# Routed up products and logits taken from the centred x1, deviation folded into the router's weights

**Profile.** One profiled execution on the slowest core, in us unless ns is written; L12 is line 12 of the kernel. 1 busy time (PEld: TensorE's weight loads), 2 busy tenths in 40 slices (PEclk: granted clock), 3 DMA queues, 4 the chain that ended last, 5 costly groups with the idle time before them and its releaser, 6 DMA issues.

```text
span 41.1 us, 750 instructions; the slowest of 8 cores (39.9 to 41.1 us)
## 1 busy us (share of the span) xinstructions
PE 34.1 (83%) x273; PEld 23.9 (58%) x273; DVE 22.3 (54%) x64; ACT 16.9 (41%) x53; POOL 10.0 (24%) x19
## 2 busy tenths in 40 slices
PE   2999999699929889559999979999999299499700
PEld 1332412345615266349676759899998299399500
DVE  0005220270499804999894242229898899984200
ACT  0850021000079997799874102579971043000000
POOL 4700500860000050000005005200190019990000
PEclk9999999999999999999999999999999999999999
DMA  0079829989989999600000000000000000000001
GB/s 0 0 260 223 60 37 232 314 288 373 347 279 330 330 322 356 220 17 16 0 0 0 0 0 0 0 0 16 0 8 0 0 0 0 0 0 0 0 19 44
DMA packets 1443, 4.21 MB, mean 102 GB/s; under 512 B 160, under 2 KB 1056, under 8 KB 1056
## 3 DMA queue, kind: packets, MB, share of 16 engines
q1 hardware_dynamic: 1296, 3.97, 33.6%
q10 hardware_dynamic: 144, 0.20, 1.4%
HBM read 4.10 MB, written 0.07 MB: 101 GB/s over the span
## 4 chain that ended last, share of the span: by engine, by line
PE 56%; DVE 26%; ACT 7%; issue 5%; DVEq 0%
PE s_ps L327 13%; PE o_ps L448 7%; PE o_ps L316 7%; ACT prob L482 7%; PE t_ps L288 5%; PE s_ps L274 5%; PE t_ps L431 5%; DVE minus_top L566 5%; DVE hid L633 4%; PE s_ps L261 4%; PE t_ps L332 3%; DVE gmask L661 3%; DVE probT L572 1%; DVE gw_sb L640 1%; PE t_ps L338 1%
## 5 line engine op out<-in xcount | busy, mean ns | idle before, releaser
L482 ACT ACTIVATE prob<-s_ps,minus_top 128x256 f32<-128x256 f32 x16 | 7.4, 482 | 5.9 <-DVE minus_top L566 5.8
L566 DVE TENSOR_REDUCE minus_top<-s_ps 128x2 f32<-128x512 f32 x8 | 5.1, 683 | 3.4 <-PE s_ps L274 3.4
L288 PE MATMUL t_ps<-q_in,prob 128*128 128x128 f32 x30 | 5.2, 288 | 1.7 <-DVE probT L572 0.9
L327 PE MATMUL s_ps<-const-bfloat16-1.0 128*32 128x512 bf16 x13 | 5.5, 594 | 0.8 <-PEq L737 0.8
L288 PEld LDWEIGHTS t_ps<-q_in,prob 128*128 128x128 f32 x30 | 3.1, 141 | 3.7 <-ACT prob L482 1.6
L448 PE MATMUL o_ps<-wd_sb,hid 128*128 128x128 f32 x34 | 4.5, 281 | 0.5 <-DVE hid L633 0.5
L407 PE MATMUL s_ps<-x2T,wg_sb 128*128 128x128 f32 x34 | 4.5, 277 | 0.0
L448 PEld LDWEIGHTS o_ps<-wd_sb,hid 128*128 128x128 f32 x34 | 4.0, 191 | 0.8 <-DVE hid L633 0.7
L407 PEld LDWEIGHTS s_ps<-x2T,wg_sb 128*128 128x128 f32 x34 | 4.1, 192 | 0.0
L254 POOL TENSOR_TENSOR gw_sb<-gate,wb 128x256 f32<-128x256 f32 (+1 forms) x3 | 3.3, 1118 | 2.9 <-ACT wb L535 2.9
L327 PEld LDWEIGHTS s_ps<-const-bfloat16-1.0 128*32 128x32 bf16 x13 | 1.6, 137 | 3.9 <-issue 3.9
(11 more groups left out here) (104 smaller groups left out, 43.8 us busy)
## 6 DMA issues: line engine op xcount, KB each, us to landing
wg_sb<-in_wgT SPq DMA_DIRECT2D x1, 1088.0 KB, 9.2
wu_sb<-in_wuT SPq DMA_DIRECT2D x1, 1088.0 KB, 11.9
wd_sb<-in_wdT SPq DMA_DIRECT2D x1, 1088.0 KB, 14.5
k_in<-in_kpack ACTq DMA_DIRECT2D x1, 192.0 KB, 3.1
v_in<-in_vpack SPq DMA_DIRECT2D x1, 144.0 KB, 5.7
q_in<-in_qpack SPq DMA_DIRECT2D x1, 130.0 KB, 2.9
mask_sb<-in_mask SPq DMA_DIRECT2D x1, 128.0 KB, 5.6
row_sb<-in_rows SPq DMA_DIRECT2D x1, 80.0 KB, 5.7
```

What stands on the lines that cost most here:

```text
L288: last = nc.tensor.transpose(t_place(u, i)[:, c, :], prob[:, u, i, c * P:(c + 1) * P], ident)
L327: nc.tensor.matmul(bank[0:ROWS, :], ones[:, 0:ROWS], ones, start=True, stop=True, skip_group_check=True)
L482: nc.scalar.activation(prob[:, u, i, :], s_place(u, i), ACT.Exp, bias=minus_top[:, h:h + 1], accum_out=z[:, h:h + 1]).then_inc(p_ready, 1)
L566: nc.vector.tensor_reduce(minus_top[:, UH * u:UH * (u + 1)], s_bank(u).rearrange("q (i k) -> q i k", k=S), AX.X, ALU.max, negate=True).the ...
```

**Old kernel.**

| what | us |
|---|---|
| median of 3 runs | 42.71 (42.67 to 42.72) |
| profiled execution, its own time | 42.95 |
| its span, slowest core (core 1) | 41.1 |
| spans of the other cores | 39.9 to 40.8 |
| TensorE (PE) busy | 34.1 (83%) |
| VectorE (DVE) busy | 22.3 (54%) |
| ScalarE (ACT) busy | 16.9 (41%) |
| GpSimd (POOL) busy | 10.0 (24%) |

**Reference program.**

```python
# per batch b: x (256 x 128), ctx (256 x 128); 16 heads of 8
x = x + cross_attention(layernorm(x), ctx, ctx, mask)      # softmax, w_o, b_o
h = layernorm(x)                                            # (x - mean) / sqrt(var + 1e-5)
# router, 32 experts in 4 groups of 8
scores = sigmoid(h @ gate_w.T)
choice = scores + gate_bias
# keep the 2 groups with the largest sum of their top 2, then the top 8 experts
w = scores[top8] / (sum(scores[top8]) + 1e-20) * 2.5
# every expert: 64 hidden units; shared expert: 128
routed = sum over top8 of w * (silu(h @ wg_e.T) * (h @ wu_e.T)) @ wd_e.T
shared = (silu(h @ wg_s.T) * (h @ wu_s.T)) @ wd_s.T
x = x + routed + shared
```

**Change tried.** The logits and the up products of all routed groups are taken from x1cT. The logits get the deviation as the scale of the exponential (minus_rstd2, one value per row); the routed up products get it through the router's weights, with the factor 2.5 (scaled_rstd2). x2T feeds only the gate products and the shared up product. Projection and x1cT products change places, and ScalarE copies x1cT. VectorE adds EPS in place of GpSimd. The group mask becomes one instruction. The spread weights are read by VectorE from PSUM in the products of all routed groups; GpSimd forms only gate times up of group 3. Gate banks are a ring of two; up products have banks of their own.

```diff
# GpSimd
             pool.wait_ge(var_ready, 2)
-            nc.gpsimd.tensor_scalar(vareps2, mean_var2[:, 1:2], EPS, None, ALU.add)
             nc.gpsimd.tensor_tensor(rstd2, vareps2, minus_half, ALU.pow)
...
-            gw_sb[1] = gate[1] * up_sb;  for k in 3..5: gw_sb[k] = gate[k] * wb
+            pool.wait_ge(gate_ready, POOL_GROUP + 1)      # POOL_GROUP = 3
+            nc.gpsimd.tensor_tensor(gw_sb[:, 3, :], gate[:, 3, :], up_sb[:, :], ALU.mult).then_inc(pool_gu_ready, 1)
# TensorE
+            matmul(m_ps[:, 0:D], oT, wo).then_inc(proj_done, 1)
             pe.wait_ge(wo_centred_ready, 1)
-            matmul(s_ps[:, 3, 0:P], wo_centred, oT).then_inc(x1cT_ps, 1)
-            matmul(m_ps[:, 0:D], oT, wo).then_inc(proj_done, 1)
+            matmul(x1cT_place, wo_centred, oT).then_inc(x1cT_ps, 1)
...
-                nc.tensor.matmul(m_ps[:, 0:E], x2T[:, :], gw, start=True, stop=True).then_inc(logit_ready, 1)
+                nc.tensor.matmul(logit_place, x1cT[:, :], gw, start=True, stop=True).then_inc(logit_ready, 1)
...
-                if k >= FFN_RING:                          # 3
-                    pe.wait_ge(gate_ready, k - FFN_RING + 1)
+                if k >= GATE_RING:                         # 2
+                    pe.wait_ge(gate_ready, k - GATE_RING + 1)
...
-            order: up 1, up 2 (deviation turned inside), logits, gate 0, up 0, gate 1 2 3,
-                   up 3, gate 4, up 4 (weights turned inside), gate 5, down 0, up 5, down 1..5
+            logits()
+            up_product(1)
+            turn_deviations()
+            for k in range(2, NFG):
+                up_product(k)
+            pe.wait_ge(x2T_ready, 1)
+            gate_product(0)
+            up_product(0)
+            gate_product(1)
+            gate_product(2)
+            spread_weights()
+            for k in range(3, NFG):
+                gate_product(k)
+            for k in range(NFG):
+                down(k)
# ScalarE
+            nc.scalar.activation(x1cT[:, :], x1cT_place, ACT.Copy).then_inc(x1cT_ready, 1)
...
-            nc.scalar.activation(rstd2T[:, :], o_ps[:, 0:P], ACT.Copy)
-            nc.scalar.activation(eneg[:, :], m_ps[:, 0:E], ACT.Exp, scale=-1.0).then_inc(eneg_ready, 1)
+            act.wait_ge(minus_rstd2_ready, 1)
+            nc.scalar.activation(eneg[:, :], logit_place, ACT.Exp, scale=minus_rstd2[:, :]).then_inc(eneg_ready, 1)
+            nc.scalar.activation(tiny[:, :], ones[:, 0:1], ACT.Silu)
...
-                    nc.scalar.activation(wb[:, :], m_ps[:, 0:P], ACT.Copy).then_inc(wb_ready, 1)
# VectorE
-            nc.vector.tensor_copy(x1cT[:, :], s_ps[:, 3, 0:P]).then_inc(x1cT_ready, 1)
...
+            nc.vector.tensor_scalar(vareps2[:, :], mean_var2[:, 1:2], EPS, None, ALU.add).then_inc(var_ready, 1)
+            dve.wait_ge(rstd_ready, 2)
+            nc.vector.tensor_scalar(minus_rstd2[:, :], rstd2[:, :], -1.0, None, ALU.mult).then_inc(minus_rstd2_ready, 1)
+            scaled = nc.vector.tensor_scalar(scaled_rstd2[:, :], rstd2[:, :], ROUTED_SCALING, None, ALU.mult)
             nc.vector.tensor_tensor(x2T[:, :], x1cT[:, :], rstd2T_place, ALU.mult).then_inc(x2T_ready, 1)
...
-            by_up(hid, gate[:, 0, :], 0, hid_ready)
-            link(nc.vector.tensor_scalar(gmask[:, :], gleft[:, 0:NG], TAKEN, None, ALU.is_equal))
-            link(nc.vector.tensor_tensor(cmask, choice, gmask.broadcast, ALU.mult))
+            link(nc.vector.scalar_tensor_tensor(out=cmask, in0=gleft.broadcast, scalar=TAKEN, in1=choice,
+                                                op0=ALU.is_equal, op1=ALU.mult))
...
-            early_wb = m_ps * rstd2T;  hid[1], hid[2] = gw_sb * early_wb;  hid[k] = up * gw_sb[k] for k in 3..5
+            by_up(hid, 0, hid_ready)
+            by_up(gw_sb, 1, gu_ready)
+            by_up(gw_sb, 2, gu_ready)
+            dve.wait_ge(wb_ps, 1)
+            dve.wait_ge(gu_ready, 2)
+            by_weights(1)                                  # hid[k] = gw_sb[k] * wb_place (PSUM)
+            by_weights(2)
+            dve.wait_ge(pool_gu_ready, 1)
+            by_weights(3)
+            for k in range(4, NFG):
+                by_up(gw_sb, k, gu_ready)
+                by_weights(k)
```

More of the change, by code:

```diff
@@ L42 @@
 NFG = len(FFN_GROUPS)
-EARLY = (1, 2)
-FFN_RING = 3
+GATE_RING = 2
+POOL_GROUP = 3
 MASKED = -float(2**100)
@@ L113, in build @@
         x1, x1cT = sb("x1", [P, D]), sb("x1cT", [P, P])
-        rstd2T, x2T = sb("rstd2T", [P, P]), sb("x2T", [P, P])
+        x2T = sb("x2T", [P, P])
+        minus_rstd2, scaled_rstd2 = sb("minus_rstd2", [P, 1]), sb("scaled_rstd2", [P, 1])
         stats2, mean_var2, rstd2 = sb("stats2", [P, 6]), sb("mean_var2", [P, 2]), sb("rstd2", [P, 1])
@@ L119, in build @@
         gbest, gtake, gleft = sb("gbest", [P, 8]), sb("gtake", [P, 8]), sb("gleft", [P, 10])
-        gmask, cmask = sb("gmask", [P, NG]), sb("cmask", [P, E])
+        cmask = sb("cmask", [P, E])
         ebest, eleft = sb("ebest", [P, 8]), sb("eleft", [P, E])
         wsel, wsum, winv, wfin = sb("wsel", [P, E]), sb("wsum", [P, 1]), sb("winv", [P, 1]), sb("wfin", [P, E, IT])
-        wb, early_wb = sb("wb", [P, P]), sb("early_wb", [P, P])
         gate = sb("gate", [P, NFG, 4 * P])
@@ L141, in build @@
         dve_step = sem("dve_step")
-        var_ready, vareps2_ready, rstd_ready = sem("var_ready"), sem("vareps2_ready"), sem("rstd_ready")
+        stats2_ready = sem("stats2_ready")
+        var_ready, rstd_ready = sem("var_ready"), sem("rstd_ready")
         xn_ready, xnT_ps, xnT_ready = sem("xn_ready"), sem("xnT_ps"), sem("xnT_ready")
@@ L157, in build @@
         x1cT_ps, x1cT_ready = sem("x1cT_ps"), sem("x1cT_ready")
-        rstd2T_ps, rstd2T_ready = sem("rstd2T_ps"), sem("rstd2T_ready")
-        x2T_ready, early_wb_ready = sem("x2T_ready"), sem("early_wb_ready")
+        rstd2T_ps, minus_rstd2_ready = sem("rstd2T_ps"), sem("minus_rstd2_ready")
+        x2T_ready = sem("x2T_ready")
         logit_ready, eneg_ready, wfin_ready = sem("logit_ready"), sem("eneg_ready"), sem("wfin_ready")
         g_ready, u_ready, gate_ready = sem("g_ready"), sem("u_ready"), sem("gate_ready")
-        up_copied, pool_gu_ready, gu_ready, gw_ready, hid_ready, wb_ps, wb_ready = sem("up_copied"), sem("pool_gu_ready"), sem("gu_ready"), sem("gw_ready"), sem("hid_ready"), sem("wb_ps"), sem("wb_ready")
+        up_copied, gu_ready, pool_gu_ready = sem("up_copied"), sem("gu_ready"), sem("pool_gu_ready")
+        hid_ready, wb_ps = sem("hid_ready"), sem("wb_ps")
         down_done, y_ready, stored = sem("down_done"), sem("y_ready"), sem("stored")
@@ L171, in build, with g_place, u_place @@
         xnT_place, q_place = t_ps[:, 1, 0:P], t_ps[:, 1, P:2 * P]
[L173 to L180, removed]
+        x1cT_place, logit_place = t_ps[:, 0, 0:P], t_ps[:, 1, 0:E]
+        rstd2T_place, wb_place = o_ps[:, 0:P], m_ps[:, 0:P]
+        UP_ORDER = (1, 2, 3, 4, 5, 0)
+        def g_place(k):
+            return t_ps[:, k % GATE_RING, 0:FFN_GROUPS[k][1] * P]
+        def u_place(k):
+            if k == 0:
+                return o_ps[:, 2 * P:3 * P]
+            first, count = FFN_GROUPS[k]
+            return s_ps[:, first // 4, first % 4 * P:(first % 4 + count) * P]
         def t_bank(u):
@@ L241, in _ @@
             pool.wait_ge(var_ready, 2)
-            nc.gpsimd.tensor_scalar(vareps2[:, :], mean_var2[:, 1:2], EPS, None, ALU.add).then_inc(vareps2_ready, 1)
-            pool.wait_ge(vareps2_ready, 1)
             nc.gpsimd.tensor_tensor(rstd2[:, :], vareps2[:, :], minus_half[:, :], ALU.pow).then_inc(rstd_ready, 1)
             pool.wait_ge(up_copied, 1)
[L247 to L256, removed]
+            pool.wait_ge(gate_ready, POOL_GROUP + 1)
+            nc.gpsimd.tensor_tensor(gw_sb[:, POOL_GROUP, :], gate[:, POOL_GROUP, :], up_sb[:, :], ALU.mult).then_inc(pool_gu_ready, 1)
         @block.tensor
@@ L383, in _ @@
             pe.wait_ge(xb_centred_ready, 1)
-            nc.tensor.matmul(s_ps[:, 3, 0:P], xb_centred[:, :], ident, start=True, stop=False)
+            nc.tensor.matmul(x1cT_place, xb_centred[:, :], ident, start=True, stop=False)
             pe.wait_ge(oT_ready, 1)
+            nc.tensor.matmul(m_ps[:, 0:D], oT[:, :], wo, start=False, stop=True).then_inc(proj_done, 1)
             pe.wait_ge(wo_centred_ready, 1)
-            nc.tensor.matmul(s_ps[:, 3, 0:P], wo_centred[:, :], oT[:, :], start=False, stop=True).then_inc(x1cT_ps, 1)
-            nc.tensor.matmul(m_ps[:, 0:D], oT[:, :], wo, start=False, stop=True).then_inc(proj_done, 1)
+            nc.tensor.matmul(x1cT_place, wo_centred[:, :], oT[:, :], start=False, stop=True).then_inc(x1cT_ps, 1)
             def turn_deviations():
                 pe.wait_ge(rstd_ready, 2)
-                nc.tensor.transpose(o_ps[:, 0:P], rstd2[:, :].broadcast_to([P, P]), ident).then_inc(rstd2T_ps, 1)
+                nc.tensor.transpose(rstd2T_place, rstd2[:, :].broadcast_to([P, P]), ident).then_inc(rstd2T_ps, 1)
             def logits():
-                pe.wait_ge(x2T_ready, 1)
```

(111 more changed lines are left out.)

**Forecast.** TensorE was taken as the bound: 12.1 us of passes, 0.2 start slip, 0.3 logits and transposes, 0.2 ring; 24.65 + 12.8 gives the residual add at 37.5 us, 1.35 us earlier. Forecast 41.35 us, range 41.0 to 41.85.

**Outcome.** Change in run time: -3.8%.

| | before | after |
|---|---|---|
| median | 42.70 us (42.67 to 42.72, 4 runs) | 41.04 us (40.90 to 41.15, 4 runs) |
| profiled execution | 42.95 us | 40.95 us |
| its span, slowest core | 41.1 us (core 1) | 39.2 us (core 5) |

The ratio of the times is 0.9622 (0.9594 to 0.9650): faster by 1.66 us.

The account below looks back on a forecast made before the run.

Parts of the forecast that it names:

- The routing starts earlier: VectorE's routing chain after the exponential of the logits: starts at about 26.65 us, 0.8 us earlier.
- The mask step: In VectorE's routing chain: took 1.09 us because GpSimd's product ran beside it; goes, with that product now after the routing.
- The weights come about 2 us earlier: End of VectorE's routing chain: the spread weights should be ready about 2 us earlier.
- TensorE becomes the bound: TensorE's stream up to the residual add: 102 passes at 0.118 us take 12.1 us; residual add at 37.5 us.
- The small terms: Additions to TensorE's 102 passes: logits and two transposes 0.3 us, the ring of two gate buffers about 0.2 us.
- The start slipped: Start of TensorE's stream: 0.2 us later, since x1cT is now multiplied second.
- VectorE keeps up: VectorE's nine products after the weights, 0.68 us per full group: end near 36.5 us, two tiles of down products behind.
- The way to the other side: Multiplications by the weights keep 1.2 us each despite PSUM; VectorE ends some 2 us later, about 42.9 us; slower: chance 0.06.

**Why the prediction was right.**

It forecast 41.35 us (41.0 to 41.85); measured are 41.04 us. The main cause is the one it named: the kernel before ended when VectorE's routing chain, and the weighted products behind it, let TensorE go on, and the change brings that chain forward until TensorE's own stream of products sets the end. From the attention output to the residual add, the kernel took 15.49 us before and 14.06 us after, on every core to 0.01 us. In the kernel before, taking away one stall of the routing chain by itself made this stretch 1.00 us shorter, and starting the chain earlier by itself 1.19 us shorter. The order of events is the one forecast; several terms of the sum missed, and part of the close number is luck.

These are rows of the kernel before, core 1, that the numbers below are read from (start us, us, engine, line, operation):

```profile
23.34 0.29 DVE L620 TENSOR_TENSOR oT<-o_ps,zT 128x128 f32<-128x128 f32 x1 [1.31 <-PE o_ps L316]
...
27.42 0.18 DVE L647 TENSOR_SCALAR eneg<-eneg 128x32 f32<-128x32 f32 x1 [0.73 <-ACT eneg L528]
...
29.54 0.29 DVE L640 TENSOR_TENSOR hid<-s_ps,gate 128x128 f32<-128x128 f32 x1
...
29.75 1.17 DVE L661 TENSOR_SCALAR gmask<-gleft 128x4 f32<-128x4 f32 x1
...
30.20 1.06 PE L431 MATMUL s_ps<-x2T,wu_sb 128*128 128x128 f32 x8
...
30.95 0.19 DVE L662 TENSOR_TENSOR cmask<-choice,gmask 128x32 f32<-128x32 f32 x1
...
32.31 0.28 DVE L672 TENSOR_SCALAR wfin<-wsel,winv 128x128 f32<-128x128 f32 x1
```

**The routing starts earlier: right.** The forecast was 0.8 us. The first instruction of the chain behind the exponential starts 3.23 us after the attention output, against 4.08 us: 0.85 us earlier. Put alone into the kernel before, the early logits made the stretch 1.19 us shorter (the time was 41.41 us against 42.73), because the earlier chain also waits less for GpSimd. Taken out of the changed kernel they made it only 0.33 us longer (the time was 41.60 us, 0.56 us more), because TensorE has other work in that time.

**The mask step was held by GpSimd's product: right, and shown.** The mask instruction, which marks the chosen expert groups, handles 4 columns and took 1.17 us; it ended at 30.92 us, 0.04 us after GpSimd's product of 1.27 us (29.61 us on). With that product left out of the kernel before it took 0.16 us, and the stretch fell by 1.00 us, to 14.49 us (the time was 41.64 us). The Trainium skill, page "SBUF — State Buffer", section "Who interferes with whom", says that VectorE in a two-port mode, or with two SBUF inputs against a GpSimd instruction that reads SBUF, contends with GpSimd for a shared port pair: the one that issues first has the pair for its whole instruction, and the other is blocked until then. The traces here agree in the time: two short instructions that were held, the mask and, with the early logits, another of the chain, end 0.04 and 0.05 us after GpSimd's product, and a held weighting, whose own work is 0.69 us, ends 0.55 to 0.57 us after it. The mask has one SBUF input, so by that rule it would be in a two-port mode, which no row here shows.

**The weights come about 2 us earlier: right.** Their last instruction starts 6.71 us after the attention output, against 8.97 us: 2.26 us. By the starts in the rows, 0.85 us of it is the earlier beginning, 1.20 us the mask step, which is gone, and 0.21 us the shared group's product, which left the middle of the chain.

**TensorE becomes the bound: right; the terms of its sum were not.** The chain that ended last is TensorE's from the first product that reads x1cT, at 24.22 us, to 36.84 us, 12.62 us, with one wait for a gate bank. The prediction priced the 102 passes of the feed-forward products at 0.118 us, 12.1 us in all; 34 passes at a stretch took 3.81 us, 0.112 us each, which makes 11.4 us. It had divided a row's busy time by its count, and that time holds the modelled end of the last matmul: 24 passes are recorded with 2.84 us from 27.52 us on, but the next group starts 2.68 us later, at 30.20 us, which is 0.112 us a pass. The small terms were too low: logits 0.41 us and two transposes 0.22 us (0.3 us forecast together), and the ring of two gate banks about 0.5 us (0.2 us forecast): 0.24 us of idle time, and the four passes behind it took 0.71 us where four cost 0.45 us. The start slipped by 0.11 us (0.2 us forecast). That the errors nearly cancelled is luck: the sum gave 14.16 us from the attention output to the residual add, measured 14.06 us.

**VectorE keeps up: right, its time in part by luck.** Its last product ends 13.18 us after the attention output; the forecast was 13.16 us. It could, because the weightings stayed short. The weights came 0.26 us earlier than forecast, and VectorE then waited 0.89 us for gates and for GpSimd's product; that the two ends agree to 0.02 us is in part chance.

**The way to the other side: a row misread.** The prediction's strongest rival was that each weighting keeps its 1.2 us, although it now reads the weights from PSUM, and that the time is then 42.9 us. The 1.2 us are the mean of two that differ (line, count, then shortest, median and longest in ns, kernel before, core 1):

```profile
L633 DVE TENSOR_TENSOR hid<-gw_sb,early_wb x2: 691/1224/1756, 33.4 to 34.0; 128x512 f32<-128x512 f32 x2
```

The first, 0.69 us, ran free; the second, 1.76 us, waited for GpSimd. With the weights copied to SBUF in the changed kernel, so that both inputs lie there, this came back: two weightings took 2.38 us in place of 1.28 us, and the time was 41.89 us, 0.85 us more, and not 42.9 us. The same section of the Trainium skill says that a VectorE instruction with at most one SBUF input, outside those modes, does not contend; the trace agrees, as with the weights in PSUM two weightings beside GpSimd's product took 1.28 us together, none more than 0.69 us.

**The parts do not add up, and need not.** Alone in the kernel before, the stall's removal was worth 1.00 us of the stretch and the early logits 1.19 us; undone in the changed kernel, the weights in PSUM are worth 0.71 us and the early logits 0.33 us. The whole gain of 1.43 us in the stretch is less than the first two together, since part of what the early logits win is the same stall, and TensorE's stream is the floor.

**What stays open.** The time fell by 1.66 us, the stretch by 1.43 us, and the other 0.2 us are not explained. Some 0.1 us lies outside the spans of the cores: the time is 1.85 to 1.90 us longer than the slowest core's span before, and 1.75 to 1.83 us after. The rest lies ahead of the attention output, as both kernels take 2.2 to 2.4 us from the start of the residual add to the end of the span; the attention output starts at 22.1 to 23.3 us before and at 21.6 to 22.8 us after, from core to core in one profile each. The change alters no operation ahead of it, and no run isolated it. Reading the weights from PSUM, taking more up products from x1cT and the ring of two gate banks were not tried one by one in the kernel before, so their shares of the 1.43 us are not known.

**What to carry to other kernels.**

A tiny VectorE instruction that takes a microsecond, or a row whose mean hides two very different durations, asks for a look at what GpSimd does in the same moment. Here GpSimd's product out of the chain's time removed the wait of the mask (0.16 us in place of 1.17 us), and one input in PSUM that of the weightings (1.28 us for two in place of 2.38 us). When a chain and a saturated engine run side by side, price the parts against the engine's floor: one part alone may bring most of the gain, and undoing it in the end may cost little. For a stream of many matmuls, divide the distance between two starts in the chain by the passes, not the busy time of a group.

**What the runs showed of the hardware.**

GpSimd's product did not hold every VectorE instruction beside it. In the kernel before with only the logits taken early, a maximum (0.20 us) and a match-and-replace (0.18 us) ran inside the product's 1.28 us at their usual length, and only the next instruction, with two SBUF inputs, waited (0.72 us against 0.19 us). GpSimd seems to be the one that waits at times. With the weights in SBUF its product was recorded with 1.57 us on all eight cores, where it takes 1.28 us with the weights in PSUM, and it had started while VectorE's weighting of 0.69 us, from 32.46 us on, was running:

```profile
32.70 1.57 POOL L255 TENSOR_TENSOR gw_sb<-gate,up_sb 128x512 f32<-128x512 f32 x1 [7.38 <-ACT gate L519]
```

That it waited for that weighting is argued from the order of the starts; no run isolates it.
